# Between two decoder layers: 8-step search, shared products on VectorE, earlier keys, split reload, another expert loop order, late weights moved

**Profiler page.** The page is one execution under the profiler, slowest core; times in us unless marked ns, Lnnn a source line. Parts: engine busy times, 40 slices in busy tenths (PEclk is TensorE's granted clock), DMA queues, the critical chain, the costliest instruction groups (busy, mean ns, idle before and its releaser), DMA issues.

```text
span 1157.5 us, 29112 instructions
## 1 busy us (share of the span) xinstructions
PE 861.2 (74%) x12409; PEld 703.1 (61%) x12409; DVE 672.0 (58%) x1899; ACT 480.9 (42%) x1249; POOL 378.1 (33%) x469
## 2 busy tenths in 40 slices
PE   5888888888737554588446877778788877888885
PEld 4666666666514433366335766677677776777775
DVE  3676777777446778011144675666666655656543
ACT  1434434344332213233123654554556545545653
POOL 2444445354203237100033343333333432332320
PEclk9999999999758866699856899999999989989988
DMA  9900000000020012311420000000000000000000
GB/s 283 318 3 3 2 3 2 2 2 2 1 91 1 1 22 89 96 35 35 82 65 6 7 8 10 5 8 9 7 9 8 9 8 4 9 7 4 5 4 6
DMA packets 35539, 36.62 MB, mean 32 GB/s; under 512 B 3807, under 2 KB 28068, under 8 KB 35282
## 3 DMA queue, kind: packets, MB, share of 16 engines
q1 hardware_dynamic: 31480, 30.17, 9.2%
q0 software_dynamic: 2048, 2.78, 1.5%
q10 hardware_dynamic: 1882, 1.81, 0.5%
HBM read 27.72 MB, written 8.45 MB: 31 GB/s over the span
## 4 chain that ended last, share of the span: by engine, by line
PE 43%; DVE 19%; ACT 14%; issue 10%; POOL 10%; DMA 2%; SPq 1%; ACTq 1%; POOLq 0%; DVEq 0%
PE bank L1618 4%; PE bank L1596 4%; PE bank L1400 4%; ACT L762 3%; PE bank L658 3%; PE bank L651 3%; PE bank L1628 3%; PE bank L1603 3%; POOL x_slots L998 2%; PE bank L1408 2%; PE bank L1646 2%; POOL weights L1545 2%; POOL weights L1531 2%; PE bank L1638 2%; DVE chain L851 2%
## 5 line engine op out<-in xcount | busy, mean ns | idle before, releaser
L521 POOL TENSOR_TENSOR weights<-weights,table 128x1 f32<-128x1 f32 x96 | 53.5, 562 | 266.5 <-DVE weights L516 266.5
L1851 DVE RECIPROCAL weights<-bank 128x64 f32<-128x64 f32 x64 | 31.0, 526 | 106.0 <-PE bank L1618 106.0
L1769 ACT ACTIVATE work<-bank,vec 128x128 f32<-128x128 f32 x256 | 74.2, 393 | 28.1 <-PE bank L1628 27.2
L625 PE MATMUL bank<-work,early 128*128 128x128 f32 x512 | 70.5, 290 | 13.5 <-ACT work L779 8.5
L625 PEld LDWEIGHTS bank<-work,early 128*128 128x128 f32 x512 | 63.0, 198 | 20.1 <-DVE work L852 7.6
L1646 PE MATMUL bank<-early,small 128*128 128x128 f32 x512 | 74.0, 292 | 1.3 <-issue 1.3
L1628 PE MATMUL bank<-weights,early 128*128 128x128 f32 x512 | 72.2, 287 | 0.0
L1513 POOL DMA_INDIRECT weights<-y_slots,idx x32 | 33.1, 1036 | 109.3 <-DMA y_slots<-early 101.8
L1646 PEld LDWEIGHTS bank<-early,small 128*128 128x128 f32 x512 | 66.9, 204 | 3.0 <-issue 1.7
L1628 PEld LDWEIGHTS bank<-weights,early 128*128 128x128 f32 x512 | 65.6, 201 | 2.0 <-issue 0.2
L762 ACT ACT_TABLE_LOAD x50 | 64.2, 1283 | 0.9
(11 more groups left out here) (321 smaller groups left out, 2350.7 us busy)
## 6 DMA issues: line engine op xcount, KB each, us to landing
early<-in_itok_BxS SPq DMA_DIRECT2D x20, 256.0 KB, 5.9
weights<-in_L_ffn_ew SPq DMA_DIRECT2D x2, 2048.0 KB, 16.5
x_slots<-r_all SPq DMA_DIRECT2D x1, 2560.0 KB, 11.2
y_slots<-early SPq DMA_DIRECT2D x16, 128.0 KB, 1.8
sw<-in_L_ffn_sw SPq DMA_DIRECT2D x4, 256.0 KB, 4.4
early<-in_sel SPq DMA_DIRECT2D x1, 1024.0 KB, 8.8
out<-x_all SPq DMA_DIRECT2D x16, 64.0 KB, 1.6
early<-in_x SPq DMA_DIRECT2D x1, 896.0 KB, 9.4
```

The source lines that it names most:

```text
L521: pool.tensor_tensor(b.rstd, b.ve, k.minus_half, ALU.pow).then_inc(rstd_ready, 1)
L625: mm = pe.matmul(bank[:, c * P:(c + 1) * P], head_halves(k, base, c, half), b.xT, start=True, stop=True)
L1769: ins = act.activation(x.hid[:, (4 * q + m) * P:(4 * q + m + 1) * P], bank[:, m * P:(m + 1) * P], ACT.Silu, bias=vec(k, "L1_ffn_b1", 4 * q ...
```

**Timings so far.**

| | before |
|---|---|
| median of 3 runs | 1167.14 us (1160.74 to 1167.6) |
| the profiled execution | 1159.32 us, span 1157.5 us |
| busy: PE, DVE, ACT, POOL | 861.2, 672.0, 480.9, 378.1 us |
| chain: ids loading and converting, to the turned keys | 330.2 to 351.7 us |
| chain: first search step to last | 352.5 to 410.8 us |
| the third last step of the search, in the chain | 405.45 to 408.14 us |
| slots ready (L1341) | 421.5 us |
| scatter, 32 issues and the last landing | 422.4 to 468.2 us |
| VectorE's last bias tile | ends 461.0 us |
| ScalarE's last context group | ends 471.0 us |
| reload lands, experts start | 481.2 us |
| one expert, in the chain | 4.99 us |
| last expert's rows stored, first gather issued | 568.0 us, 568.8 us |
| granted clock 344 to 362, 362 to 386, 386 to 411 us | 0.61, 0.98, 0.70 |
| granted clock 421.5 to 468, 481.4 to 566 us | 0.76, 0.96 |

**Reference program.**

```python
def _L0_ffn_ref(x, gate_w, gate_b, ew1, ew3, ew2, sw1, sw3, sw2):
    def _swiglu(x, w1, w3, w2):
        return jax.nn.silu(x @ w1) * (x @ w3) @ w2
    logits = flat @ gate_w
    scores = jax.nn.softmax(logits.astype(jnp.float32), -1) + gate_b
    _, topi = jax.lax.top_k(scores, K)                      # K = 2
    weights = jnp.take_along_axis(logits, topi, axis=-1) * ROUTE_SCALE
    capacity = math.ceil(N * K / n_experts * 1.25)          # 320
    def per_expert(gid, w1, w3, w2):
        match = topi == gid
        assigned = match.any(-1)
        w_tok = jnp.sum(jnp.where(match, weights, 0.0), -1)
        wm = jnp.where(assigned, w_tok, -jnp.inf)
        vals, idx = jax.lax.top_k(wm, capacity)
        valid = assigned[idx]
        xs = flat[idx]
        y = _swiglu(xs, w1, w3, w2) * jnp.where(valid, vals, 0.0)[:, None]
        return (idx, y)
    idxs, ys = jax.vmap(per_expert)(jnp.arange(n_experts), ew1, ew3, ew2)
    out = jnp.zeros_like(flat).at[idxs.reshape(-1)].add(ys.reshape(-1, Dx))
    shared = jax.vmap(lambda w1, w3, w2: _swiglu(flat, w1, w3, w2))(sw1, sw3, sw2)
    return (out + shared.mean(0)).reshape(Bx, Tx, Dx)
```

**Patch.**

- The searches have eight steps each instead of nine, and the lower one starts from a threshold of 1. Two casts and a copy are dropped, and one comparison with zero.
- The shared experts' product silu(h1) * h3 moves from GpSimd (the last group's from VectorE) to VectorE, which reads h3 straight from PSUM; ScalarE no longer copies h3 or the output. One piece is dealt to each search step, on TensorE and on VectorE.
- Two shared pieces, not three, stand before the keys are turned; ScalarE converts the first token ids behind the fourteenth silu instead of ahead of the first.
- The four bias tiles come after all shared pieces.
- The reload is six transfers: three for experts 0 to 3, then three for the rest, with a semaphore each.
- In the expert loop the tokens of expert e + 2 are turned before the outputs of expert e, and the banks change places.
- The late weights (3 MB) are loaded once the first tile of layer 1 has used its gather, and not along with it.

```diff
-RADIX_STEPS = 9
+RADIX_STEPS = 8
+FIRST_EXPERTS = 4
...
-def late_sync(sp, k):
+def late_sync(sp, k, snd):
 
     A = k.A
     late = [(k.w1_exp1.rearrange("p (e h) -> p e h", h=H1), A["L1_ffn_w1"].rearrange("e d h -> d e h")),
             (cut(k.w2_exp1, D), A["L1_ffn_w2"].rearrange("(m e) h d -> (e h) m d", e=EPB)),
             (k.sel, k.sel_table[:, 0:M1 * P])]
     sp.wait_ge(k.y_stored, 16 * 2 * E0)
+    sp.wait_ge(snd.varZ, 1)
     for dst, src in late:
         sp.dma_start(dst, src).then_inc(k.late_loaded, 16)
...
-    for j in range(ROWS0):
-        sp.dma_start(tokens[:, :, j, :], rows[:, j * P:(j + 1) * P, :].rearrange("e p d -> p e d"))\
-          .then_inc(s.x_loaded, 16)
-    sp.dma_start(tokens[0:REST0, :, ROWS0, :], rows[:, ROWS0 * P:, :].rearrange("e p d -> p e d"))\
-      .then_inc(s.x_loaded, 16)
+    for w, loaded in ((slice(0, FIRST_EXPERTS), s.x_loaded), (slice(FIRST_EXPERTS, E0), s.x_loaded_rest)):
+        for j in range(ROWS0):
+            sp.dma_start(tokens[:, w, j, :], rows[w, j * P:(j + 1) * P, :].rearrange("e p d -> p e d"))\
+              .then_inc(loaded, 16)
+        sp.dma_start(tokens[0:REST0, w, ROWS0, :], rows[w, ROWS0 * P:, :].rearrange("e p d -> p e d"))\
+          .then_inc(loaded, 16)
 
 
 def dispatch_pool(pool, k, s):
-    b = shared_buffers(k)
     pool.wait_ge(k.pro.zero_out, 32)
-    for j in range(TILES // 4 - 1):
-        for m in range(4):
-            i = 4 * j + m
-            if m == 2 and j:
-                pool.wait_ge(s.sh_kept, j)
-                w = slice((j - 1) * 512, j * 512)
-                pool.tensor_tensor(k.r_all[:, w], k.x2_all[:, w], b.sh, ALU.add).then_inc(s.r_done, 1)
-            pool.wait_ge(s.hid_kept, i + 1)
-            if j > 1:
-                pool.wait_ge(s.sh_ps, j - 1)
-            pool.tensor_tensor(b.g[j % 2][m], b.s1[i % 2], b.h3[i % 2], ALU.mult).then_inc(s.g_done, 1)
     pool.wait_ge(s.slots_done, 1)
...
-    b.s1, b.h3 = [[c(512) for _ in range(2)] for _ in range(2)]
-    b.sh = c(512)
+    b.s1 = [c(512) for _ in range(2)]
     b.out = k.bank[0][3]
     return b
 
 
-def shared_pieces(groups):
-
-
-    for j in range(groups):
+def shared_pieces():
+
+
+    for j in range(TILES // 4):
         yield "hidden", j, 0
         yield "hidden", j, 1
         if j:
@@ -1023,16 +1013,8 @@
             yield "out", j - 1, 1
         yield "hidden", j, 2
         yield "hidden", j, 3
-
-
-def shared_rest(j):
-
-    yield "out", j - 1, 0
-    yield "out", j - 1, 1
-    for m in range(4):
-        yield "hidden", j, m
-    yield "out", j, 0
-    yield "out", j, 1
+    yield "out", TILES // 4 - 1, 0
+    yield "out", TILES // 4 - 1, 1
...
     if part == "hidden":
         i = 4 * j + m
         if i > 1:
-            pe.wait_ge(s.hid_kept, i - 1)
+            pe.wait_ge(s.g_done, i - 1)
         x2T = k.x2T_all[:, j * 512:(j + 1) * 512]
         w = slice(m * P, (m + 1) * P)
         pe.matmul(k.bank[1][i % 2 * 2][:, :], k.sw1[:, w], x2T, start=True, stop=True)
@@ -1049,7 +1031,7 @@
         if m == 0:
             pe.wait_ge(s.g_done, 4 * j + 4)
             if j:
-                pe.wait_ge(s.sh_kept, j)
+                pe.wait_ge(s.r_done, j)
...
+def shared_vector(dve, k, s, part, j, m):
+    b = shared_buffers(k)
+    if part == "hidden":
+        i = 4 * j + m
+        dve.wait_ge(s.hid_kept, i + 1)
+        if j > 1 and m == 0:
+            dve.wait_ge(s.sh_ps, j - 1)
+        dve.tensor_tensor(b.g[j % 2][m], b.s1[i % 2], k.bank[1][i % 2 * 2 + 1][:, :], ALU.mult).then_inc(s.g_done, 1)
+    elif m == 1:
+        w = slice(j * 512, (j + 1) * 512)
+        if j == 0:
+            dve.wait_ge(k.pro.zero_out, 32)
+        dve.wait_ge(s.sh_ps, j + 1)
+        dve.scalar_tensor_tensor(k.r_all[:, w], b.out[:, :], 0.5, k.x2_all[:, w], ALU.mult, ALU.add).then_inc(s.r_done, 1)
...
+    def hidden_kept(i):
+        act.wait_ge(s.hid_ps, i + 1)
+        act.activation(b.s1[i % 2], k.bank[1][i % 2 * 2][:, :], ACT.Silu).then_inc(s.hid_kept, 1)
+
+    for i in range(TILES - 2):
+        hidden_kept(i)
     ids_converted(0)
     ids_converted(1)
-
-    def shared_kept(j):
-        act.wait_ge(s.sh_ps, j + 1)
-        if j:
-            act.wait_ge(s.r_done, j)
-        act.activation(b.sh, b.out[:, :], ACT.Copy, scale=0.5).then_inc(s.sh_kept, 1)
-
-    def hidden_kept(i):
-        act.wait_ge(s.hid_ps, i + 1)
-        if i > 1:
-            act.wait_ge(s.g_done, i - 1)
-        act.activation(b.s1[i % 2], k.bank[1][i % 2 * 2][:, :], ACT.Silu)
-        act.activation(b.h3[i % 2], k.bank[1][i % 2 * 2 + 1][:, :], ACT.Copy).then_inc(s.hid_kept, 1)
-
-    groups = TILES // 4
-    for j in range(groups):
-        if j == groups - 1:
-            shared_kept(j - 1)
-        for m in range(4):
-            if m == 2 and 0 < j < groups - 1:
-                shared_kept(j - 1)
-            hidden_kept(4 * j + m)
-    shared_kept(groups - 1)
+    hidden_kept(TILES - 2)
+    hidden_kept(TILES - 1)
     ids_converted(2)
     ids_converted(3)
...
-    ffn = list(shared_pieces(TILES // 4 - 1))
-    for _ in range(3):
-        shared_tensor(pe, k, s, *ffn.pop(0))
+    pieces = list(shared_pieces())
+    shared_tensor(pe, k, s, *pieces.pop(0))
+    shared_tensor(pe, k, s, *pieces.pop(0))
     pe.wait_ge(s.keyed, 1)
     for n, src in enumerate((v.hi, v.lo)):
         for l in range(2):
@@ -1225,8 +1192,7 @@
         for i in range(RADIX_STEPS):
             pe.wait_ge(s.count, search * (RADIX_STEPS + 1) + i + 1)
             pe.matmul(v.tot[:, 0:3], k.same_expert, v.cnt, start=True, stop=True).then_inc(s.total, 1)
-            if ffn:
-                shared_tensor(pe, k, s, *ffn.pop(0))
+            shared_tensor(pe, k, s, *pieces.pop(0))
...
-    dve.memset(v.thr2, 0.0)
+    dve.memset(v.thr2, 1.0)
     link(dve.tensor_scalar(sign_i, bits, 31, -2147483648, ALU.arith_shift_right, ALU.bitwise_or))
     link(dve.tensor_tensor(key_i, bits, sign_i, ALU.bitwise_xor))
     dve.tensor_scalar(hi_i, key_i, 16, None, ALU.logical_shift_right)
     link(dve.tensor_scalar(lo_i, key_i, 65535, None, ALU.bitwise_and))
-    dve.tensor_copy(v.hi, hi_i)
-    link(dve.tensor_copy(v.lo, lo_i))
-
-    dve.scalar_tensor_tensor(v.hi, v.hi, 1.0, v.asg, ALU.add, ALU.mult)
-    dve.scalar_tensor_tensor(v.lo, v.lo, 1.0, v.asg, ALU.add, ALU.mult).then_inc(s.keyed, 1)
+
+    dve.scalar_tensor_tensor(v.hi, hi_i, 1.0, v.asg, ALU.add, ALU.mult)
+    dve.scalar_tensor_tensor(v.lo, lo_i, 1.0, v.asg, ALU.add, ALU.mult).then_inc(s.keyed, 1)
     dve.wait_ge(s.keys_ps, 1)
     dve.tensor_copy(v.hiT, v.turned[:, 0:W])
     link(dve.tensor_copy(v.loT, v.turned[:, W:2 * W]))
+
+    pieces = list(shared_pieces())
 
     def search(n, values, t, need):
 
@@ -1303,24 +1269,22 @@
                 ins = dve.tensor_scalar(scratch, values, v.cand[:, c:c + 1], 0.0, ALU.is_ge, ALU.add,
                                         accum_out=v.cnt[:, c:c + 1])
             ins.then_inc(s.count, 1)
+            shared_vector(dve, k, s, *pieces.pop(0))
             dve.wait_ge(s.total, n * (RADIX_STEPS + 1) + i + 1)
             link(dve.tensor_scalar(v.enough, v.tot[:, 0:3], need, 0.0, ALU.is_ge, ALU.add, accum_out=v.reached))
             link(dve.scalar_tensor_tensor(t, v.reached, step, t, ALU.mult, ALU.add))
 
     search(0, v.hiT, v.thr, k.cap)
-    dve.tensor_scalar(v.gt, v.hiT, v.thr, 0.0, ALU.is_gt, ALU.add, accum_out=v.cnt[:, 0:1]).then_inc(s.count, 1)
+    dve.tensor_scalar(v.hi, v.hiT, v.thr, 0.0, ALU.is_gt, ALU.add, accum_out=v.cnt[:, 0:1]).then_inc(s.count, 1)
 
     dve.wait_ge(s.total, RADIX_STEPS + 1)
     link(dve.scalar_tensor_tensor(v.loT, v.hiT, v.thr, v.loT, ALU.is_equal, ALU.mult))
     link(dve.tensor_scalar(v.need2, v.tot[:, 0:1], -1.0, float(CAP), ALU.mult, ALU.add))
-    link(dve.tensor_copy(v.hi, v.gt))
     search(1, v.loT, v.thr2, v.need2)
     dve.tensor_scalar(v.gt2, v.loT, v.thr2, 0.0, ALU.is_gt, ALU.add, accum_out=v.cnt[:, 0:1]).then_inc(s.count, 1)
+    link(dve.tensor_scalar(v.nz, v.loT, v.thr2, None, ALU.is_equal))
     dve.wait_ge(s.total, 2 * (RADIX_STEPS + 1))
     dve.scalar_tensor_tensor(v.rem, v.tot[:, 0:1], -1.0, v.need2, ALU.mult, ALU.add)
-    link(dve.tensor_scalar(v.nz, v.loT, 0.0, None, ALU.is_gt))
-
-    link(dve.scalar_tensor_tensor(v.nz, v.loT, v.thr2, v.nz, ALU.is_equal, ALU.mult))
     dve.tensor_tensor_scan(v.sign, v.ones, v.nz, 0.0, ALU.mult, ALU.add).then_inc(s.sums, 1)
     dve.wait_ge(s.offsets, 1)
     link(dve.tensor_copy(v.off, v.tot[:, 0:1]))
@@ -1340,13 +1304,10 @@
         link(dve.tensor_reduce(v.slotF[:, n * TILES:(n + 1) * TILES], cut(v.asg, E0), X, ALU.add))
     dve.tensor_copy(k.idx[:, :], v.slotF).then_inc(s.slots_done, 1)
     weights_vector(dve, link, k, v)
-    structural_bias(dve, link, k, s, 0)
-    shared_added(dve, k, s, TILES // 4 - 2)
-    shared_last_vector(dve, k, s)
-    structural_bias(dve, link, k, s, 1)
-    shared_added(dve, k, s, TILES // 4 - 1)
-    structural_bias(dve, link, k, s, 2)
-    structural_bias(dve, link, k, s, 3)
```

(39 more changed lines are left out.)

**Predicted.** One chain between the layers (keys, search, scatter, reload, experts, first gather) sets the time; gains 7.6 + 8 + 4 + 7 + 5, about 32 us, give 1135 us, 8 times in 10 between 1123 and 1150.

**After the run.**

| | before | after |
|---|---|---|
| median (lowest to highest) | 1166.78 us (1160.74 to 1167.6), 4 runs | 1131.65 us (1126.01 to 1134.18), 4 runs |
| the profiled execution, its span | 1159.32, 1157.5 us | 1131.47, 1129.5 us |
| busy: PE, DVE, ACT, POOL | 861.2, 672.0, 480.9, 378.1 us | 864.8, 666.3, 470.2, 359.1 us |
| instructions | 29112 | 29032 |

What follows compares the result with a forecast made beforehand.

Steps and rivals of the forecast that it cites:

- Keys: Turned keys before the search: two pieces first and ids later, about 7 us, plus 0.6 us for two dropped casts.
- Search: Both searches: sixteen steps of 2.75 us, 2 us between, 5 us for slow first steps, against 58.3 us; gain 7 us.
- Behind the search: Stretch after the search, between the layers: a further gain of 1 us.
- The step count counted as a gain: Searches: sixteen steps in place of eighteen, counted within the search's 7 us gain as time leaving the end.
- Reload: Reload before the experts, 9.8 us in one go: four experts are a quarter; later bias and context leave 4 us.
- Expert loop: Experts: turning ahead of outputs takes ACT's 0.45 us copy off PE's path, 0.5 us times 14, 7 us.
- Gather: First gather, 7.9 us beside 3 MB of late weights: alone nearer the scatter's 2.2 us, gain 5 us.
- The way to a slower kernel: Search: PE's pieces at lower clock, 4.4 us steps, 14 us more; reload 3 us later; about 1171 us; slower 0.02.

**Why the prediction was right on the time and off in its parts.**

The forecast was 1135 us, between 1123 and 1150 us; measured were 1131.65 us. The main cause of the 35 us is the dispatch between the layers: with keys, search and shared products changed alone the kernel took 1140.5 us against 1159.53 us (ratio 0.9835, interval 0.9765 to 0.9905), and its trace reached the first row sums of layer 1 20.9 us sooner, of 33.0 us for the whole change. By the traces of the kernels before and after this is 7.5 us for the keys, 13.1 us for the search and 0.3 us behind it. The rest is 6.5 us in the expert loop, 3.2 us at the reload and 2.4 us at the gathers.

That the sum of the forecast (32 us) came so close to the 33.0 us is in part luck: the search was forecast 6 us too low, and the gathers, the reload, the part behind the search and the expert loop together about 5 us too high.

- Keys, forecast 7.6 us: 7.5 us. Right, and for the stated reason: with two pieces and not three ahead of the keys, in the kernel before and nothing else, they were turned 7.0 us sooner and the kernel took 1152.39 us (ratio 0.9932). The later id conversions and the two dropped casts share the other 0.5 us.
- Search, forecast 7 us: 13.1 us. This term was mis-sized. The prediction took a step of 2.75 us, 2 us between the searches and 5 us more for pieces at TensorE's lower clock. A quiet step took 2.52 us: the product (0.60 us) fits under the wait for the sum, and the sum took 0.40 us where the quiet steps before, from which the 2.75 us came, had it at 0.60 us and a granted clock of 0.70. At the granted clock of 0.86 and 0.92 in the two searches only three sums stood behind a piece. Beyond sixteen quiet steps (40.3 us) there were 5.7 us, 0.8 us for the copies of the keys among them; the prediction had 7 us there without the copies. The forecast had named GpSimd's stretching of VectorE's small instructions, and that is the largest share: the candidates and the updates of the threshold were 7.2 us longer in the kernel before, and with 14 such products added on GpSimd to the kernel after the search took 52.6 us and not 46.0 us. Two steps fewer are 5.1 us of the search. These two account for nearly all of it; what is left, about 1 us, was not tested by itself.
- Behind the search, forecast 1 us: 0.3 us.
- The step count counted as a gain: wrong at the end. With nine steps the search was 5.1 us longer, the experts started 1.2 us later in one profile and 0.7 us in another, and the time was 1127.65 us, a ratio to the kernel before of 0.9699 where eight steps gave 0.9703. The gains measured by putting one part back don't add up, and what leaves the search does not all leave the end, because behind the slots another path was the longer one: the shared products left over, the bias tiles, the last token ids and the context groups.
- Reload, forecast 4 us: 3.2 us, but by another limit than the reload. Its first part landed near 453.8 us and the experts began at 458.8 us, right behind ScalarE's last context group. The prediction had said that bias tiles and context end just before the reload; they ended after it. With two bias tiles put ahead of the shared pieces the experts began 5.4 us sooner and the kernel took 1123.19 us, a ratio to the kernel before of 0.967.
- Expert loop, forecast 7 us: 6.5 us. The forecast took ScalarE's copy of the turned tokens off TensorE's path, and it left the chain: 4.99 us per expert became 4.5 us, and with the old order and the old banks put back the copy was in the chain again and the stage took 87.4 us, not 80.9 us. How much the banks' new places gave by themselves was not tested.
- Gather, forecast 5 us: 4.7 us at the first gather, but 2.3 us were given back. The prediction did not ask what the late weights would meet next: the second gather, 7.42 us beside them. With the late weights back in their old place the stretch from the first gather's issue to the row sums took 30.7 us again and not 28.2 us, so the move is worth 2.5 us. The Trainium skill, page "DMA: Bandwidth & Descriptors", section "Issuing engines are not separate DMA queues", says that transfers of all issuing engines run on the same 16 DMA engines and interleave; the rows agree, 3.15 us alone and 6.18 to 7.94 us beside 3 MB.
- The way to a slower kernel, TensorE held at its lower clock by the wait for the product in the same step, did not happen beyond the first step of each search: there a shared piece took 3.8 and 3.3 us in the chain, and the searches had a granted clock of 0.86 and 0.92.

**What to carry to other kernels.**

Tiny instructions in a serial loop can pay several times their length for an engine next door (0.23 us became 1.28 us here): look at the mean of a small instruction against its shortest one, and move elementwise work off the neighbour into a wait that the loop has anyway. Before splitting a transfer, look which path ends last at the place where it is waited for; here a second path, started by the order of VectorE's work, was already longer. A bulk load moved off one small transfer landed on the next one here: ask for the one after it.

**What was unexpected in the hardware.**

- A three-column VectorE instruction of 0.23 us took 1.28 us when GpSimd's 128x512 product had started 0.01 us ahead of it, while one that reads PSUM kept its 0.22 us under the same kind of product.
- The rest of layer 1, from its first row sums to the end, took 551.6 to 564.1 us in the ten profiles, although its instructions are the same in all; two profiles of one kernel (nine steps) differed by 6.8 us there. A spread of this size hides the late weights (2.5 us) and the step count (0.7 to 1.2 us at the experts) in the medians, so those are read from the traces alone. It goes with the granted clock of the stretch: the shortest (551.6 us) had 0.94 and 434 us of busy TensorE, the longest (564.1 us) 0.91 and 448 us. Why the clock was granted differently to the same instructions stays open.
